# A bias network's first layer from row and column sums, with eight matmuls moved ahead of the first exponential

### What is the reference?

```python
# layer 0: mixture of two softmaxes over 3x3-pooled keys (28 x 28), 8 heads of 16
attn = softmax(q . k2 / 4); attn = (attn * pi).sum(over the 2 mixtures)
x = conv1x1(attn . v, w_out) * inv * bn_gamma + bn_beta + x
# layer 1: channel layernorm, q, k, v, 56 x 56 queries and keys, 8 heads of 16
sim = q . k * 16 ** -0.5 + bias[None]
out = conv1x1(softmax(sim) . v, w_out) + residual
# the bias
rel = sign(rel) * log(abs(rel) + 1.0)
h = leaky(rel . w0 + b0)        # two inputs: a row distance and a column distance
h = leaky(h . w1 + b1)
bias = h . w2 + b2
```

### What does the change do?

The first layer's sum is split. Two small matmuls, ahead of everything, give the column terms (all 224 distances with their channels) and the row terms (28); ScalarE takes them out of PSUM, once as they are and once times 0.1. Each round of 448 is then one addition with broadcasts: on VectorE, with its leaky ReLU, for rounds 0 and 1, and on GpSimd for the others, whose leaky ReLU is 0.1 z + relu(0.9 z), with the second term by ScalarE. The second layer's leaky ReLU is made in the same way, by two activations and an addition on GpSimd. This leaves 14 large matmuls; eight stand at steps -15 to -8, in PSUM banks outside the ring, and six at steps 1 to 11. The load of x is cut in two halves behind the small loads, the pooling's first two operations follow the halves, the second group's weights are loaded at step 3, the sum of x goes from VectorE (step 0) to ScalarE (step -6), and the residual's activation from step 1 to step 4.

```diff
-NET = [(step - depth, depth) for step in range(ROUNDS + 2) for depth in (2, 1, 0) if 0 <= step - depth < ROUNDS]
+NET = [(0, 1), (1, 1), (2, 1), (0, 2), (3, 1), (1, 2), (2, 2), (3, 2), (4, 1), (5, 1), (4, 2), (6, 1), (5, 2), (6, 2)]
+NET_AT = [-15, -15, -14, -14, -12, -12, -9, -8, 1, 3, 5, 7, 9, 11]
+DVE_ROUNDS, LATE = 2, 4
...
-        for n in range(len(NET)):
-            put(n + n // 6, "b", "n", n)
+        for n, at in enumerate(NET_AT):
+            put(at, "b", "n", n)
...
@@ sync
             sp.dma_start(cst[:, :], consts).then_inc(small_loaded, 16)
-            sp.dma_start(src[:, :], x).then_inc(x_loaded, 16)
             sp.dma_start(sml[:, :], small).then_inc(small_loaded, 16)
...
+            for k in range(2):
+                half = slice(k * (N // 2), (k + 1) * (N // 2))
+                sp.dma_start(src[:, half], x[:, half]).then_inc(x_loaded[k], 16)
             sp.dma_start(mix, mixes).then_inc(mix_loaded, 16)
...
@@ gpsimd
             load_group(pool, 0)
-            load_group(pool, 1)
...
+            def begin_round(r):
+                if r == DVE_ROUNDS:
+                    pool.wait_ge(ends_taken, 2)
+                G.tensor_tensor(by_place(hidden[r]), by_column(columns10, r), by_row(rows10), ALU.add).then_inc(begun_pool, 1)
+            def bend_round(r):
+                pool.wait_ge(hinged, r - DVE_ROUNDS + 1)
+                G.tensor_tensor(hidden[r], hidden[r], hinge[r % 2], ALU.add).then_inc(first_pool, 1)
...
+                G.tensor_tensor(lots[:, r % 3, 0:TC], lots[:, r % 3, 0:TC], lots[:, 3 + r % 2, 0:TC], ALU.add).then_inc(second_made, 1)
...
@@ tensor
-                    mm(o, sml[:, S_W0Y:S_W0Y + 128], rows, start=True, stop=False)
-                    mm(o, sml[0:1, S_W0X:S_W0X + 128], columns.broadcast_to([1, TCOLS, SPAN]),
-                       start=False, stop=True).then_inc(net_mm, 1)
...
+                w, made = ((S_W1, hidden[r]), (S_W2, lots[:, r % 3, 0:TC]))[depth - 1]
+                mm(P[:, bank_of(job), 0:TC], sml[:, w:w + 128], made, start=True, stop=True).then_inc(net_mm, 1)
...
+            mm(P[:, PV, 0:DR], sml[0:1, S_W0X:S_W0X + 128], pos[0:1, 3, 0:DR], start=True, stop=True)
+            mm(P[:, PV, DR:DR + SPAN], sml[:, S_W0Y:S_W0Y + 128], posq[:, :], start=True, stop=True).then_inc(ends_made, 1)
...
@@ scalar
+                A(hinge[r % 2], hidden[r], ACT.Relu, scale=9.0).then_inc(hinged, 1)
...
+                A(lots[:, r % 3, 0:TC], made, ACT.Identity, bias=bar[:, B_TENTH + 1:B_TENTH + 2], scale=0.1)
+                A(lots[:, 3 + r % 2, 0:TC], made, ACT.Relu, bias=bar[:, B_NINE:B_NINE + 1], scale=0.9).then_inc(net_act, 1)
...
@@ vector
+            for r in range(DVE_ROUNDS):
+                V.tensor_tensor(by_place(hidden[r]), by_column(columns, r), by_row(rows), ALU.add).then_inc(begun_dve, 1)
...
+                V.scalar_tensor_tensor(out=hidden[r], in0=hidden[r], scalar=0.1, in1=hidden[r],
+                                       op0=ALU.mult, op1=ALU.max).then_inc(first_dve, 1)
...
-                if s == 0:
-                    V.tensor_reduce(out=bar[:, B_SUM:B_SUM + 1], in_=src[:, :], op=ALU.add, axis=AX.X).then_inc(sums_of_x, 1)
```

More of the change, by code:

```diff
@@ L64 @@
 A_Q, A_K, AW = 0, 2, 4
-NET = [(step - depth, depth) for step in range(ROUNDS + 2) for depth in (2, 1, 0) if 0 <= step - depth < ROUNDS]
-NET_HIDDEN = [layer for layer in NET if layer[1] < 2]
+NET = [(0, 1), (1, 1), (2, 1), (0, 2), (3, 1), (1, 2), (2, 2), (3, 2), (4, 1), (5, 1), (4, 2), (6, 1), (5, 2), (6, 2)]
+NET_AT = [-15, -15, -14, -14, -12, -12, -9, -8, 1, 3, 5, 7, 9, 11]
+B_TENTH, B_NINE, BW = 52, 54, 55
+DVE_ROUNDS, LATE = 2, 4
 RING, RING0, PV = 3, 4, 7
@@ L76 @@
 AHEAD = 1
+ASIDE, SIDE, FIRST_VALUES = "n", 3, ("v", 0, 0)
 SUMS0, RDEN = 6, 4
@@ L380, in number @@
         self.order, count = [], {}
+        self.aside = {job for (s, w), jobs in self.jobs.items() if s < 0 for job in jobs if job[0] in ASIDE or job == FIRST_VALUES}
+        self.side = []
         self.last_jobs = {job for (s, w), jobs in self.jobs.items() if s >= BASE[-1] for job in jobs}
@@ L402, in add @@
     def add(self, job, count):
+        if job in self.aside:
+            self.nth[job] = count.get(job[0], 0)
+            count[job[0]] = self.nth[job] + 1
+            if job != FIRST_VALUES:
+                self.side.append(job)
+            return
         if job in self.last_jobs:
@@ L412, in last @@
     def last(self, kind, match):
-        return max(self.nth[j] + 1 for j in self.order if j is not None and j[0] in kind and match(j))
+        return max(self.nth[j] + 1 for j in self.nth if j[0] in kind and match(j))
 PLAN = Plan()
 def bank_of(job):
+    if job == FIRST_VALUES:
+        return SIDE
+    if job in PLAN.aside:
+        return PLAN.side.index(job) % SIDE
     return bank_at(PLAN.ring[job])
@@ L494, in build, with by_place, by_column, by_row @@
         lots = flat[:, 3 * ROUNDS * TC:3 * ROUNDS * TC + 10 * 448].bitcast(F32).rearrange("p (a n) -> p a n", n=448)
+        whole_probs = probs[:, :, :, :].rearrange("p a h n -> p (a h n)")
+        rows_free = tall.rearrange("p y x -> p (y x)")
+        hidden = [whole_probs[:, TC * r:TC * (r + 1)] if r < LATE else rows_free[:, TC * (r - LATE):TC * (r - LATE + 1)]
+                  for r in range(ROUNDS)]
+        hinge = [lnt[:, k, :] for k in range(2)]
+        columns, rows, columns10, rows10 = (early[:, at:at + n] for at, n in (
+            (4430, DR), (4430 + DR, SPAN), (4430 + DR + SPAN, DR), (4430 + 2 * DR + SPAN, SPAN)))
+        def by_place(a):
+            return a.rearrange("p (c a) -> p c a", a=SPAN)
+        def by_column(a, r):
+            return a[:, TCOLS * r:TCOLS * (r + 1)].unsqueeze(2).broadcast_to([128, TCOLS, SPAN])
+        def by_row(a):
+            return a.unsqueeze(1).broadcast_to([128, TCOLS, SPAN])
         early_sums = keys[1][:, :, :].rearrange("p a n -> p (a n)").bitcast(F32)[:, NP:NP + SUMS0 * QB]\
@@ L518, in build @@
         d_rden = nc.dram_tensor("d_rden", (RDEN, 4, QB), F32)
-        small_loaded, mix_loaded, x_loaded = sem("small_loaded"), sem("mix_loaded"), sem("x_loaded")
+        small_loaded, mix_loaded, x_loaded = sem("small_loaded"), sem("mix_loaded"), [sem(f"x_loaded{k}") for k in range(2)]
         wg_loaded, wg_ready, wout_ready = [sem("wg_loaded0"), sem("wg_loaded1")], sem("wg_ready"), sem("wout_ready")
@@ L526, in build @@
         pos_steps, logs_made = sem("pos_steps"), sem("logs_made")
-        net_mm, net_act, net_dve = sem("net_mm"), sem("net_act"), sem("net_dve")
+        net_mm, net_act = sem("net_mm"), sem("net_act")
+        ends_made, ends_taken, begun_dve, begun_pool, hinged = (sem(n) for n in (
+            "ends_made", "ends_taken", "begun_dve", "begun_pool", "hinged"))
+        first_dve, first_pool, second_made, tenths_made = (sem(n) for n in (
+            "first_dve", "first_pool", "second_made", "tenths_made"))
         table_made, table_stored = sem("table_made"), sem("table_stored")
@@ L843, in stack, with table @@
                     stack_rest(job)
+            def begin_round(r):
[5 more added lines that the diff above has]
+                G.tensor_tensor(hidden[r], hidden[r], hinge[r % 2], ALU.add).then_inc(first_pool, 1)
             def network(job):
[L846 to L848 removed]
+                r, depth = NET[job[1]]
+                if depth == 2:
                     return
[L850 removed]
+                if r + DVE_ROUNDS < LATE:
+                    bend_round(r + DVE_ROUNDS)
+                pool.wait_ge(net_act, job[1] + 1)
+                G.tensor_tensor(lots[:, r % 3, 0:TC], lots[:, r % 3, 0:TC], lots[:, 3 + r % 2, 0:TC], ALU.add).then_inc(second_made, 1)
+            def table(r):
+                pool.wait_ge(net_act, NET.index((r, 2)) + 1)
                 made = back(r)[:, ::-1, :]
@@ L893, in _ @@
             pool.wait_ge(small_loaded, 32)
+            for r in range(DVE_ROUNDS, LATE):
+                begin_round(r)
             pool.wait_ge(marks_loaded, 8 * 16)
@@ L896, in _ @@
             for s in range(-PRE, LAST + POST):
+                if s == -4:
+                    pool.wait_ge(pooled_made, 1)
+                    for r in range(LATE, ROUNDS):
+                        begin_round(r)
+                if s in (-1, 0, 2):
+                    bend_round((-1, 0, 2).index(s) + LATE)
+                for r in range(ROUNDS):
+                    if s == NET_AT[NET.index((r, 2))] + 14 - r:
+                        table(r)
                 for w in "ab":
@@ L908, in _ @@
                         wipe(j)
-                if s == -1:
+                if s == -3:
+                    stack_rest(("k", 0, 1, 0))
+                if s == 3:
+                    load_group(pool, 1)
+                if s == 9:
                     scale_weights(1)
+                if s == 13:
+                    G.memset(lone[:, :, :], 0.0).then_inc(lone_blank, 1)
                 for k, at in ((0, BASE[ROWS8]), (1, BASE[FIRST1])):
@@ L933, in _, with side_free @@
```

(117 more changed lines are left out.)

24 lines of the change are left out of this document (3 added, 21 removed).

### Where does the old version spend its time?

One profiled execution on the slowest core, in us unless ns is written; L12 is line 12 of the kernel. 1 busy time (PEld: TensorE's weight loads), 2 busy tenths in 40 slices (PEclk: granted clock), 3 DMA queues, 4 the chain that ended last, 5 costly groups with the idle time before them and its releaser, 6 DMA issues.

```text
span 994.3 us, 18881 instructions; the slowest of 8 cores (971.9 to 994.3 us)
## 1 busy us (share of the span) xinstructions
PE 928.5 (93%) x7131; PEld 305.5 (31%) x7131; DVE 774.6 (78%) x1992; ACT 620.3 (62%) x822; POOL 314.1 (32%) x356
## 2 busy tenths in 40 slices
PE   1899999899999999999999999999999999999997
PEld 0222233233322333223333334433343222222322
DVE  4876788789867898678987667777788988788653
ACT  1165778688856888568877863235544555556675
POOL 5112336465453554445621212145411001011100
PEclk9667999999968999679999989999999999999998
DMA  5000014711000100001007022225555555553560
GB/s 144 0 1 2 2 28 59 160 29 22 12 11 20 30 22 12 12 27 41 13 20 171 1 74 59 58 57 120 121 122 121 121 122 121 121 134 89 130 142 8
DMA packets 27154, 63.51 MB, mean 64 GB/s; under 512 B 10344, under 2 KB 10692, under 8 KB 26904
## 3 DMA queue, kind: packets, MB, share of 16 engines
q1 hardware_dynamic: 19448, 54.11, 23.3%
q0 software_dynamic: 7616, 8.19, 3.7%
HBM read 60.37 MB, written 1.88 MB: 63 GB/s over the span
## 4 chain that ended last, share of the span: by engine, by line
PE 76%; DVE 14%; ACT 4%; issue 3%; DMA 1%; POOL 1%; SPq 0%; ACTq 0%; DVEq 0%; POOLq 0%
PE P L1089 21%; PE P L996 13%; PE P L1066 8%; PE P L1113 6%; DVE maxes L1514 6%; PE P L1008 6%; PE P L1044 4%; DVE junk L1537 3%; PE P L1173 3%; PE P L1082 3%; ACT probs L1347 2%; PE P L1049 2%; PE P L1015 2%; PE P L1150 1%; PE P L1205 1%
## 5 line engine op out<-in xcount | busy, mean ns | idle before, releaser
L1347 ACT ACTIVATE probs<-P 128x896 f32<-128x896 f32 (+1 forms) x560 | 479.3, 878 | 221.8 <-PE P L1066 128.3
L1514 DVE TENSOR_REDUCE maxes<-P 128x1 f32<-128x392 f32 (+1 forms) x800 | 402.3, 557 | 84.6 <-PE P L996 82.8
L1089 PE MATMUL P<-probs,vals 128*17 128x224 f32 (+2 forms) x3048 | 287.5, 451 | 0.2 <-ACT probs L1347 0.2
L1537 DVE CUSTOM_DVE_ANT_1 junk<-P,mstage 112x392 bf16<-112x392 f32 x448 | 232.1, 562 | 55.1 <-PE P L1008 49.4
L996 PE MATMUL P<-keys,q_stack 24*128 24x392 f16 (+1 forms) x800 | 192.9, 360 | 12.4 <-DVE maxes L1514 3.4
L996 PEld LDWEIGHTS P<-keys,q_stack 24*128 24x128 f16 (+1 forms) x800 | 57.4, 92 | 242.1 <-DVE maxes L1514 132.2
L1049 PE MATMUL P<-q_two,keys 25*128 25x448 f16 x672 | 129.7, 379 | 0.0
L1008 PE MATMUL P<-keys,q_stack 48*112 48x392 f16 x448 | 94.8, 372 | 11.6 <-DVE maxes L1537 9.1
L1066 PE MATMUL P<-bstage,flip 112*56 112x448 f16 (+1 forms) x616 | 94.6, 391 | 0.0
L830 POOL TENSOR_SCALAR high<-projected,marks 128x448 f16<-128x448 f32 (+1 forms) x33 | 45.5, 1379 | 131.4 <-ACT projected L1356 131.0
L1089 PEld LDWEIGHTS P<-probs,vals 128*17 128x17 f32 x3048 | 51.3, 96 | 93.9 <-issue 72.5
(11 more groups left out here) (155 smaller groups left out, 816.4 us busy)
## 6 DMA issues: line engine op xcount, KB each, us to landing
mstage<-t_bf SPq DMA_DIRECT2D x64, 343.0 KB
bstage<-t_hi SPq DMA_DIRECT2D x12, 514.5 KB
bstage<-t_lo SPq DMA_DIRECT2D x12, 514.5 KB
mstage<-t_back SPq DMA_DIRECT2D x8, 686.0 KB
lone<-t_lone SPq DMA_DIRECT2D x16, 257.2 KB
rwide<-d_rden POOLq DMA_DIRECT2D x12, 224.0 KB, 5.4
sums<-d_rden POOLq DMA_DIRECT2D x11, 224.0 KB, 5.4
wg<-in_wg POOLq DMA_DIRECT2D x6, 386.0 KB, 5.2
```

The lines of the kernel that those rows point to most:

```text
L1089: last = mm(P[32 * h:32 * h + HD + 1, PV, own], table[:, kt, h, :], probs[:, REAL[s] % 3, h, own], start=kt == 0 and part == 0, stop=kt == ...
L1347: A(probs[:, n % 3, 2 * p:2 * p + 2, 0:w], P[:, bank:bank + 2, 0:w], ACT.Exp).then_inc(exp_done, 1)
L1514: V.tensor_reduce(out=maxes0[0:size, unit.i % 2, t, HALVES[r], c:c + 1], in_=P[0:size, bank_of(job), 0:HALF], op=ALU.max, axis=AX.X).then_ ...
L1537: V.tensor_tensor_reduce(out=junk[:, PLAN.nth[job] % 3, 0:KC].rearrange("q (n a) -> q n a", n=W), in0=P[0:QT, bank_of(job), 0:KC].rearrang ...
```

### How long did it take before?

| what | value |
|---|---|
| time, median of 2 runs | 989.18 us |
| profiled execution | 996.08 us |
| its span, core 2 (slowest of 8; the others 971.9 to 991.9) | 994.3 us |
| TensorE busy | 928.5 us (93%) |
| VectorE busy | 774.6 us (78%) |
| ScalarE busy | 620.3 us (62%) |
| GpSimd busy | 314.1 us (32%) |
| TensorE on the chain that ended last | 76% |

### What was expected?

The prediction took TensorE to set the pace where the change acts: 17 us gained behind the first exponential less about 2 us ahead of it, -15 us carried to the end, giving 974 us, with a range of 963 to 984.

### Did it help?

Run time went down by 1.6%.

The kernel takes 975.05 us (median of 11 runs, 973.71 to 982.48) against 991.85 us before (10 runs). The ratio is 0.984, with a 95% interval of 0.981 to 0.987: 12.6 to 18.6 us less. Two of the ten runs before (1008.24 and 1016.39 us) fell in a slower state of the chip and are left out of the ratio; the median of the other eight is 990.55 us. The forecast was 974 us.

The account below looks back on a forecast made before the run.

Parts of the forecast that it names:

- the prediction's sum: Whole kernel: 17 us gained behind the first exponential less about 2 us lost ahead of it, so -15 us.
- 26 us leave TensorE's queue: After the first exponential: of 32.6 us of network matmuls, the first layer's 17.5 us and eight others' 8.6 us go.
- 17 us of it are gained over 24 steps at 2.9 us each: After the first exponential: 24 steps at about 2.9 us and six remaining matmuls take 76 us instead of 93.
- the head costs 2 us: Ahead of the first exponential: two or three half-clock matmuls cost about 5 us, VectorE gives 3 back; net about 2 us.
- the pooling would start about when it did: Ahead of the first exponential: small loads land earlier, but VectorE's two rounds let pooling start at most a microsecond or two sooner.
- it is carried to the end: After the 24 steps: what follows is bound by TensorE too, so the -15 us last to the kernel's end.

### Why the prediction's sum was right and two of its terms were not

**Main cause.** The gain is time of TensorE behind the first exponential: the network's matmuls left its queue. It could be had because the network's work on VectorE and its hand-overs between engines left with it; which of the two mattered more is not shown. The stretch from the first exponential to the end of the fourth unit fell from 96.9 to 78.0 us (mean of eight cores) when the network's matmuls there fell from 32.6 to 7.4 us. With 25.7 us of matmuls whose results are unused put beside them after the change, 33.2 us in all, and all else of the change in place, it took 96.7 us again, and the kernel 1000.19 us. So the relief of VectorE, the sum on ScalarE and the loads give nothing there of their own accord. Some of that cost is clock (0.88 on core 0 from 90 to 120 us instead of 1.00), but not most of it: on core 5 the clock from 60 to 150 us was no lower than after the change (0.93 against 0.91), and the stretch took 16.3 us more. With 15.7 us of such matmuls put back it took 85.7 us, and the kernel 988.33 us.

**What TensorE's time needs to become a gain.** Taken out of the kernel before on its own, TensorE's time is worth next to nothing. With the first layer's seven pairs of matmuls cut to one column (14.8 us less work) the stretch fell by 1.3 us only, and the kernel took 989.0 us. With the matmuls of all 21 jobs cut (22.5 us less) it grew to 108.7 us, and the kernel took 1002.02 us. In both the network still went matmul, ScalarE's bias, VectorE's leaky ReLU, next matmul, in one of three PSUM banks, with TensorE waiting in the queue. In the second the granted clock was 0.65 and 0.56 from 90 to 150 us instead of 1.00. The change takes 15 of the 21 jobs out of the ring behind the first exponential, and 13.7 us of leaky ReLU and sum of x off VectorE, which has 60 us of maxima to do there before and after; on core 0 the clock stays at 1.00 from 90 to 150 us. No run took VectorE's share away and left the hand-overs, so the two are not separated. The Trainium skill (TensorE: Matmul & The Clock Gate, section "A second HAM failure mode: psum-queue depth-cycling") tells of a kernel whose TensorE idled briefly between its groups of matmuls so often that its clock went back and forth between its two levels. The run with 21 jobs cut looks like that, but the run with seven pairs cut does not: TensorE stood idle as long from 90 to 150 us (4.9 us of 60 on core 0 in both) at a clock of 1.00 and 0.94. So what took the clock down stays open.

**That 26 us leave TensorE's queue.** Right: 25.2 us did (32.6 less 7.4).

**That 17 us of it are gained over 24 steps at 2.9 us each.** The direction and the mechanism were right, the size came from two wrong readings that partly cancel. The stretch from 52 to 145 us has 48 exponentials of two heads and three of the short last tile, which makes 27 steps, not 24. And a step without the network takes 2.1 to 2.4 us, not 2.9: most units behind take 14.8 to 17.1 us for seven steps. 27 steps at 2.35 us and 6.5 us of matmuls would be 70 us instead of 93, so 23 us; 18.9 us were measured over the first 28 steps. The first unit holds the rest: it took 31.1 us, and the three behind it 15.1 to 16.1 each. The clock from 60 to 90 us was still 0.74 on core 0; how much of the unit is clock is not separated.

**That the head costs 2 us.** This is the step that failed: it cost 6.9 us. From the end of the pooling to the first exponential it was as forecast (30.6 us before, 32.8 us after on the slowest cores, so 2.2 us more). That the pooling would start about when it did is right as well (13.8 us against 13.5 on those cores). What the prediction did not have is that GpSimd's additions for the network now run beside VectorE's pooling: the pooling's operations took 1.75 to 1.9 us instead of 0.94 to 0.97, and it ended at 26.3 us instead of 21.4. With those additions held back until the pooling was done, and the matmuls that need them one or two steps later, its operations took 0.94 to 0.98 us, the first exponential started at 56.4 us instead of 59.1, and the fourth unit ended 2.6 us earlier. So 2.7 us of the 6.9 are shown to come from those additions.

**That it is carried to the end.** Nearly: 14.7 us after the seventh unit, 13.0 us at the last.

**What the sum left out.** The seventh unit gained 2.6 us that no term had. Before, on core 0, GpSimd waited 4.6 us there for the denominators to return from DRAM, beside transfers of 210 GB/s, and TensorE 3.3 us for GpSimd. Holding the tables' stores back after the change brought 0.6 us of it back. In the kernel before with only the first layer's matmuls cut, GpSimd's wait was 2.1 us and the unit took 16.1 us, though its tables were stored and loaded as before. So the cause stays open.

**From cores to the metric.** The mean core gained 13.0 us and the median of the kernel's time 15.5 us (990.55 less 975.05). The metric takes the slowest core, and in the profiled executions the spans lie within 10.8 us of each other after and 22.4 us before; part of the measured gain is that.

**How much of the hit was luck.** The sum was 17 us gained less 2 lost. Up to the fourth unit the trace has 18.9 gained and 6.9 lost, so 12.0 us. That the kernel still gained 15.5 us, against 15 forecast, comes from the seventh unit and from the spread of the cores, which the sum did not have.

### What carries over to other kernels?

A bottleneck engine's busy time is worth its price only if nothing else holds the same queue: ask of each piece that is taken away what work and which hand-overs on other engines go with it, and which stay and leave TensorE waiting. Read the granted clock beside the busy time: an engine can be just as busy and do less. Put work into the idle head of a kernel only after looking at what runs there on the engine beside it: GpSimd's two-operand additions made VectorE's take 1.78 us instead of 0.97. Count steps by the program's own marks (here one copy of sums a unit) on all cores before pricing a step.

### What did the runs show of the hardware that was not expected?

TensorE was slower with less to do. With the bias network's matmuls cut to one column each in the kernel before, the granted clock was 0.65 from 90 to 120 us and 0.56 from 120 to 150 us, where it was 1.00 with them, and the kernel took 8 us more (ratio 1.0083). TensorE's idle time does not explain it: with only the first layer's matmuls cut it was the same 4.9 us from 90 to 150 us, at a clock of 1.00 and 0.94. The cause stays open.

VectorE and GpSimd took turns. After the change, on core 0, these ran at the same time, GpSimd's first:

```profile
17.73 1.83 POOL L903 TENSOR_TENSOR bstage<-bstage 128x448 f32<-128x448 f32 x1
19.52 1.86 POOL L894 TENSOR_TENSOR probs<-probs,lnt 128x448 f32<-128x448 f32 x1
```

```profile
18.61 1.78 DVE L1622 TENSOR_TENSOR mstage<-mstage 128x784 f32<-128x784 f32 x1
20.42 1.79 DVE L1624 TENSOR_TENSOR mstage<-mstage,cst 128x784 f32<-128x784 f32 x1
```

Alone, the additions on GpSimd took 1.13 us and the operations on VectorE 0.97 us. Here each ended about that long after the other's had ended: GpSimd's first at 19.56 us, VectorE's first at 20.39, GpSimd's second at 21.38. The Trainium skill (SBUF — State Buffer, section "SBUF: two separate sides") has the two engines share a pair of ports under an exclusive lock, for a VectorE operation with two SBUF inputs against a GpSimd operation that reads SBUF; these rows agree. The cost is not even in every case, though: in the kernel before, GpSimd's one-operand scalings of the weights stood beside the same pooling, and there they were stretched (1.00 us, against 0.45 us later) while VectorE's operations kept their 0.97 us.
